# Expert results scaled by their gates and summed in memory by accumulating scatters, in a two-layer transformer with experts

## The diff under test

- `results` (two rows per token) is replaced by three tables `sums0` to `sums2` with one row per token, one for each round. SP clears all three from an input of zeros during attention block 0.
- The gates go to memory (`gates`) at the end of each routing. Inside the loop POOL gathers the 128 gates of each tile, four bytes per row, and ACT multiplies the result by them in its copy to `YS`.
- The scatters add to memory. A scatter waits until the one before it has landed.
- The combine loads 2 MB and is one addition per piece. Token rows are laid out by partition in the rows stored, the lists and the loads.
- In block 1 the quarters 2 and 3 of the combine and the normalisation of quarters stand at other places in DVE's and POOL's order.
- Routing without a preceding combine makes the logits after all blocks' transposes.

```diff
+            for sums in g.sums_dram:
+                sp.dma_start(sums.rearrange("(p t) d -> p (t d)", p=P), dram["zeros"].partition_broadcast(P)).then_inc(g.sums_cleared, 16)
...
-        rows = g.rows_dram.rearrange("(t p) d -> p t d", p=P)
+        rows = g.rows_dram.rearrange("(p t) d -> p t d", t=NT)
...
+            sp.wait_ge(g.gate_values, 2 * k)
+            for n in range(2):
+                sp.dma_start(g.gates_dram[NT * P * n:NT * P * (n + 1), :].rearrange("(p t) o -> p (t o)", t=NT), g.GATE[n][:]).then_inc(g.gates_stored, 16)
...
-                if b:
-                    logits(pe, b - 1)
-            logits(pe, BLOCKS - 1)
+                if b and gathered:
+                    logits(pe, [b - 1])
+            logits(pe, [BLOCKS - 1] if gathered else range(BLOCKS))
...
+def gather_gates(pool, g, j):
+    pool.indirect_dma_start(g.GS[:, j % XSLOTS:j % XSLOTS + 1], None, g.gates_dram, bass.IndirectOffsetOnAxis(ap=g.GIDX[:, j:j + 1], axis=0)).then_inc(g.gs_loaded[j % XSLOTS], 16)
...
-        for n in range(2):
-            at = (NT * n + first) * P
-            sp.dma_start(g.places[q][:, n, t:t + end - first, :], g.y_dram[at:at + (end - first) * P, :].rearrange("(t p) d -> p t d", p=P)).then_inc(g.g_loaded[k], 16)
+        rows = g.sums_dram[r][0:NT * P, :].rearrange("(p t) d -> p t d", t=NT)
+        sp.dma_start(g.places[q][:, 0, t:t + end - first, :], rows[:, first:end, :]).then_inc(g.g_loaded[k], 16)
...
-            dve.wait_ge(g.g_loaded[k], (r + 1) * 32)
-            for t in range(first, end):
-                last = dve.scalar_tensor_tensor(X[:, t, :], g.places[q][:, 0, t - QT * q, :], g.GATE[0][:, t:t + 1], X[:, t, :], ALU.mult, ALU.add)
-            step(last)
-            for t in range(first, end):
-                last = dve.scalar_tensor_tensor(X[:, t, :], g.places[q][:, 1, t - QT * q, :], g.GATE[1][:, t:t + 1], X[:, t, :], ALU.mult, ALU.add)
+            dve.wait_ge(g.g_loaded[k], (r + 1) * 16)
+            last = dve.tensor_tensor(X[:, first:end, :], g.places[q][:, 0, first - QT * q:end - QT * q, :], X[:, first:end, :], ALU.add)
...
-                if j >= 2:
-                    landed(j - 2)
+                if j >= 1:
+                    landed(j - 1)
                 pool.wait_ge(g.y_ready, base + j + 1)
-                pool.indirect_dma_start(g.y_dram, bass.IndirectOffsetOnAxis(ap=g.SIDX[:, j:j + 1], axis=0), g.YS[:, j % XSLOTS, :], None).then_inc(g.y_stored[j % XSLOTS], 16)
+                pool.indirect_dma_start(g.sums_dram[r], bass.IndirectOffsetOnAxis(ap=g.SIDX[:, j:j + 1], axis=0), g.YS[:, j % XSLOTS, :], None, compute_op=ALU.add).then_inc(g.y_stored[j % XSLOTS], 16)
+                if j + XSLOTS < TILES:
+                    gather_gates(pool, g, j + XSLOTS)
...
+            pool.wait_ge(g.gates_stored, (r + 1) * 32)
+            for j in range(XSLOTS):
+                gather_gates(pool, g, j)
+            pool.wait_ge(g.sums_cleared, 3 * 16)
...
-                act.activation(g.YS[:, slot, :], O[c % 2][:, 0:D], ACT.Copy).then_inc(g.y_ready, 1)
+                act.wait_ge(g.gs_loaded[slot], (slot_use(i, c, slot) + 1) * 16)
+                act.activation(g.YS[:, slot, :], O[c % 2][:, 0:D], ACT.Copy, scale=g.GS[:, slot:slot + 1]).then_inc(g.y_ready, 1)
...
-            for q in range(QUARTERS):
+            for q in range(2):
                 quarter_root(pool, g, 0, q)
...
+                if turn in (1, 2):
+                    quarter_root(pool, g, 0, turn + 1)
...
-                quarter_normalised(dve, g, 0, q)
...
             combined(0)
+            quarter_normalised(dve, g, 0, 0)
...
-                if turn < QUARTERS - 1:
-                    combined(turn + 1)
+                if turn == 0:
+                    combined(1)
+                    quarter_normalised(dve, g, 0, 1)
...
+                if turn in (2, 3):
+                    quarter_normalised(dve, g, 0, turn)
+                if turn in (1, 2):
+                    combined(turn + 1)
```

More of the change, by code:

```diff
@@ L1229, in moe_layer @@
         g.IDX, g.SIDX, g.EXP = ab("IDX", [P, TILES], I32), ab("SIDX", [P, TILES], I32), ab("EXP", [P, TILES], I32)
+        g.GIDX, g.GS = ab("GIDX", [P, TILES], I32), ab("GS", [P, XSLOTS])
         if layer == 0:
@@ L1300, in route_constants @@
 def route_constants():
-    rows = [np.tril(np.ones((E, E))).reshape(-1), E - np.arange(E), np.arange(P), np.arange(TILES), NT * P + 1 + np.arange(TILES) % 2]
+    rows = [np.tril(np.ones((E, E))).reshape(-1), E - np.arange(E), np.arange(P), np.arange(TILES)]
     same = np.tile(np.concatenate(rows), (P, 1))
-    token = np.arange(NT)[None, :] * P + np.arange(P)[:, None] + 1
-    return np.concatenate([same, token], axis=1).astype(np.float32)
+    token = np.arange(P)[:, None] * NT + np.arange(NT)[None, :] + 1
+    spare = np.tile(NT * P + 1 + np.arange(P)[:, None], (1, TILES))
+    return np.concatenate([same, spare, token], axis=1).astype(np.float32)
 PLACE_STEPS = 8, 3
@@ L1317, in route_tokens @@
     first_load = layer == 1 or turn == 0
+    gathered = layer == 0 and turn == 1
     FC = 4
@@ L1352, in spread, with logits @@
         return col.unsqueeze(2).broadcast_to(each)
-    def logits(pe, b):
+    def logits(pe, blocks):
         for c in range(KC):
[L1356 to L1362, removed]
+            for b in blocks:
+                R.wait_drained(pe, ("zT", b, c))
+                if b == 0 and c == 0:
+                    pe.wait_ge(g.rwn_ready, layer + 1)
+                    R.wait_free(pe, ("lg",))
+                last = pe.matmul(R.bank(("lg",))[rows_of(b), :], g.RWN[:, c, :], g.ZNT[:, c, BT * P * b:BT * P * (b + 1)], start=(c == 0), stop=(c == KC - 1))
+        if blocks[-1] == BLOCKS - 1:
             R.filled(last, ("lg",))
@@ L1405, in gates @@
         step(dve.reciprocal(g.TMAX[:], g.TMAX[:]))
-        for n in range(2):
-            step(dve.tensor_tensor(g.GATE[n][:], g.SUMS[:, n, :], g.TMAX[:], ALU.mult))
+        if layer == 1:
+            for n in range(2):
+                dve.tensor_tensor(g.GATE[n][:], g.SUMS[:, n, :], g.TMAX[:], ALU.mult).then_inc(g.gate_values, 1)
         if layer == 0:
+            for n in range(2):
+                step(dve.tensor_tensor(g.GATE[n][:], g.SUMS[:, n, :], g.TMAX[:], ALU.mult))
             step(dve.tensor_tensor(g.TOP[:], g.GATE[0][:], g.GATE[1][:], ALU.add))
@@ L1412, in gates @@
             for n in range(2):
-                step(dve.tensor_tensor(g.GATE[n][:], g.GATE[n][:], g.TOP[:], ALU.mult))
+                dve.tensor_tensor(g.GATE[n][:], g.GATE[n][:], g.TOP[:], ALU.mult).then_inc(g.gate_values, 1)
     def place_pairs(dve, step):
@@ L1477, in make_lists @@
             R.wait_drained(dve, ("index", n))
-        step(dve.tensor_tensor(g.ROWS1[:], g.ROWS1[:], g.ROW1[:], ALU.add))
+        step(dve.scalar_tensor_tensor(g.GIDX[:], g.ROWS1[:], 1.0, g.ROW1[:], ALU.subtract, ALU.add))
         step(dve.scalar_tensor_tensor(g.SIDX[:], g.ROWS1[:], 1.0, g.NONE[:], ALU.subtract, ALU.add))
@@ L1882, in _ @@
                     scatter(j - SCATTER_LAG)
-            landed(TILES - 2)
             landed(TILES - 1)
@@ L2594, in build @@
         g.xs_loaded = [sem(f"xs_loaded{n}") for n in range(XSLOTS)]
+        g.gs_loaded = [sem(f"gs_loaded{n}") for n in range(XSLOTS)]
+        g.gate_values, g.gates_stored, g.sums_cleared = sem("gate_values"), sem("gates_stored"), sem("sums_cleared")
         g.y_stored = [sem(f"y_stored{n}") for n in range(XSLOTS)]
@@ L2600, in build @@
         g.rows_dram = nc.dram_tensor("rows", (NT * P, D), F32, kind="Internal").ap()
-        g.y_dram = nc.dram_tensor("results", (2 * NT * P + 2, D), F32, kind="Internal").ap()
+        g.sums_dram = [nc.dram_tensor(f"sums{r}", ((NT + 1) * P, D), F32, kind="Internal").ap() for r in range(3)]
+        g.gates_dram = nc.dram_tensor("gates", (2 * NT * P, 1), F32, kind="Internal").ap()
         with ExitStack() as weights:
@@ L2785, in layouts @@
     m["route"] = route_constants()
+    m["zeros"] = np.zeros((NT + 1) * D, f)
     m["earlier"] = mybir_bf16(np.stack([np.triu(np.ones((P, P), f), 1), np.ones((P, P), f)], axis=1))
```

## What the kernel has to compute

```python
# layer 0, LOOPS = 2 rounds
for _ in range(LOOPS):
    z_norm = _rmsnorm(z, norm_w)
    scores = softmax(z_norm @ router_w)
    topk_vals, topk_idx = top_k(scores, 2)
    topk_vals = topk_vals / (sum(topk_vals) + EPS)
    for e in range(8):
        mixed = mixed + flat_cw[:, e:e + 1] * _swiglu(flat_z, w1[e], w3[e], w2[e])
    z = z + mixed
# layer 1, one round, with biases and a shared expert
y = einsum('etd,te->td', outs, gate_dense)      # outs: 8 experts, two gates per token
z = (silu(xt @ ws1.T + bs1) * (xt @ ws3.T + bs3)) @ ws2.T + bs2
x = _layernorm(x + (y + z))
```

## Where the time went without the edit

| what | value |
|---|---|
| time, median of 3 | 1467.94 us (1463.52 to 1473.27) |
| the profiled execution's own time | 1465.05 us |
| its span in the trace | 1463.2 us |
| PE busy | 1236.6 us (85%) |
| DVE busy | 804.2 us (55%) |
| ACT busy | 532.6 us (36%) |
| POOL busy | 481.9 us (33%) |
| DMA traffic | 87.34 MB |

### Profiler output for the unedited kernel

How to read it: one execution, slowest core, us unless ns; L and a number is a source line. 1 busy time by engine, 2 the same in 40 slices (tenths; PEclk the granted TensorE clock), 3 DMA queues, 4 the chain that set the end, 5 groups by cost and what they waited for, 6 DMA issues and landing times. The chain is left out here.

```text
span 1463.2 us, 27803 instructions
## 1 busy us (share of the span) xinstructions
PE 1236.6 (85%) x10137; PEld 985.7 (67%) x10138; DVE 804.2 (55%) x1694; ACT 532.6 (36%) x1034; POOL 481.9 (33%) x554
## 2 busy tenths in 40 slices
PE   4769989986599999549999995499999969999990
PEld 3645555553599999529999984277777735569980
DVE  5588888873533333363333327647778845125447
ACT  1446777644222222252222221234543422104440
POOL 2245444523244333124443320111223210017751
PEclk9979999998699999769999997799999999999995
DMA  6000000006411111322311113000000034002225
GB/s 219 23 1 2 2 2 2 2 29 240 172 46 50 47 47 43 129 76 64 100 50 47 47 32 130 1 9 9 15 9 9 2 107 174 0 26 90 90 75 172
DMA packets 47204, 87.34 MB, mean 60 GB/s; under 512 B 7481, under 2 KB 30802, under 8 KB 45842
## 3 DMA queue, kind: packets, MB, share of 16 engines
q1 hardware_dynamic: 29618, 46.70, 9.2%
q0 software_dynamic: 11408, 31.74, 6.9%
q10 hardware_dynamic: 6096, 7.77, 1.5%
HBM read 62.47 MB, written 23.72 MB: 59 GB/s over the span
## 5 line engine op out<-in xcount | busy, mean ns | idle before, releaser
L2036 PE MATMUL psum<-ROWS_T,PLACE_G 128*128 128x128 f32 x3120 | 372.6, 278 | 1.9 <-DVE PLACE_G L1973 1.9
L2036 PEld LDWEIGHTS psum<-ROWS_T,PLACE_G 128*128 128x128 f32 x3120 | 362.7, 194 | 2.9 <-ACT ROWS_T L1920 1.3
L1871 POOL DMA_INDIRECT results<-YS,SIDX x117 | 122.4, 1046 | 273.3 <-ACT YS L1945 257.9
L1983 DVE TENSOR_TENSOR HH<-psum,SLT 128x512 f32<-128x512 f32 x78 | 54.0, 692 | 254.2 <-PE psum L2036 254.2
L1748 POOL DMA_INDIRECT XS<-rows,IDX x117 | 117.6, 1005 | 184.8 <-DVE IDX L1472 108.6
L2048 PE MATMUL psum<-EXPERTS,HH 128*128 x624 | 147.3, 380 | 0.0
L1945 ACT ACTIVATE YS<-psum 128x256 f32<-128x256 f32 x117 | 44.9, 383 | 263.5 <-PE psum L2048 263.5
L437 DVE TENSOR_REDUCE MX<-psum 128x4 f32<-128x1024 f32 (+1 forms) x96 | 112.9, 1218 | 22.8 <-PE psum L264 14.4
L2048 PEld LDWEIGHTS psum<-EXPERTS,HH 128*128 128x128 f32 x624 | 112.9, 191 | 12.1
L1973 DVE COPY PLACE_G<-EXPERTS 128x2048 f32 x78 | 97.3, 1250 | 28.5 <-issue 27.1
L1932 ACT ACTIVATE SLT<-psum 128x512 f32<-128x512 f32 x78 | 46.6, 597 | 88.3 <-PE psum L2036 88.3
(11 more groups left out here) (383 smaller groups left out, 2253.3 us busy)
## 6 DMA issues: line engine op xcount, KB each, us to landing
EXPERTS<-in_wa SPq DMA_DIRECT2D x8, 1024.0 KB, 10.8
EXPERTS<-in_wb SPq DMA_DIRECT2D x8, 512.0 KB, 8.8
rows<-SHARED ACTq DMA_DIRECT2D x8, 512.0 KB, 6.2
WA<-in_wa SPq DMA_DIRECT2D x8, 512.0 KB, 8.8
X<-in_x SPq DMA_DIRECT2D x8, 256.0 KB, 11.0
EXPERTS<-in_ctxT SPq DMA_DIRECT2D x8, 256.0 KB, 2.7
SHARED<-results SPq DMA_DIRECT2D x4, 512.0 KB, 8.2
PLACE_J<-results SPq DMA_DIRECT2D x4, 512.0 KB, 8.7
```

Source lines behind the costliest of these rows:

```text
L1871: pool.indirect_dma_start(g.y_dram, bass.IndirectOffsetOnAxis(ap=g.SIDX[:, j:j + 1], axis=0), g.YS[:, j % XSLOTS, :], None).then_inc(g.y_s ...
L1983: dve.tensor_tensor(g.HH[:, c % 2, :, :].rearrange("p f t -> p (f t)"), H3[c % 2][:, 0:FH], g.SLT[:, c % 2, :, :].rearrange("p f t -> p (f ...
L2036: last = pe.matmul(bank[:, P * f:P * (f + 1)], g.WCUR[:, c % 2, n, FH * half + P * f:FH * half + P * (f + 1)], g.ROWS_T[:, c % 2, n, :], s ...
```

## On the chip

New time over old: 1.022, so slower.

The changed kernel takes 1502.84 us (median of 4 executions, 1496.48 to 1507.71), the kernel before 1470.2 us (median of 4). The ratio is 1.022, with a 95% interval of 1.0192 to 1.0248: it is slower by about 33 us. The profiled execution of the changed kernel took 1507.71 us, the longest of its four, with a span of 1505.9 us, while the one before took 1465.05 us with 1463.2. So the two traces differ by 42.7 us, 10 us more than the medians.

The account below looks back on a forecast made before the run. The prediction took POOL's issue of three indirect DMAs to bound layer 1's loop. Its terms, 35 + 5 + 3 - 21, gave 22 us more, 1490 us, range 1465 to 1525.

Parts of the forecast that it names:

- POOL becomes the bound of layer 1's loop: Layer 1's loop: three indirect DMAs with gaps need 4.0 us of POOL per tile, against scatters 2.87 us apart before.
- the landing of the scatter before: Layer 1's loop: landing, 2.8 us from issue, is covered by the two gathers behind it unless adding lengthens it past 3.7 us.
- The loop and its end: Layer 1's loop: about 35 us more for 35 of the 39 tiles, and 5 us more at its end.
- its own 4.0 us: Layer 1's loop: POOL's time per tile for three indirect DMAs with their gaps, with a scatter of 1.19 us.
- The adding scatter was priced like the plain one: Layer 1's loop: an adding scatter was taken to cost POOL 1.19 us.
- the price of a gate gather: Tile loops: a gate gather costs POOL what a row gather costs, about 1.0 us, since both make 128 row descriptors.
- The end of the loop: Layer 1's loop: the last four scatters have no gathers between them and go one landing apart, 5 us more.
- The combines give back 21 us: Combines: one addition replaces two multiply-adds per quarter; kernel's end 8 us and first load 1, layer 0's rounds 8, block 1 4.
- the combine between layer 0's rounds: Combine between layer 0's two rounds: it should give back 8 us.
- Block 1: Block 1: the first quarters of the combine there should give back 4 us.
- Storing the gates costs 3 us, clearing nothing: Routings: storing the gates costs some 3 us in three routings; clearing the tables is hidden behind attention.
- Layer 0's loops, which were to hide the third DMA: Layer 0's two loops: scatters are 5.3 us apart at the loop's end, so both should hide the third DMA.

## Afterwards

### Why the kernel got slower, and where the prediction held

**The main cause.** The kernel got slower because layer 1's tile loop, which PE bounded at 2.87 us per tile before, now takes 4.65 us per tile, and the stage from its first transpose to the first load of the combine 194.6 us in place of 119.1. With plain scatters, without gate gathers in the loops and with two scatters in flight, but with all the rest of the change, the same stage took 118.7 us and the kernel 1421.56 us. Two bounds of the same height hold the loop. One is POOL's issue time: an adding scatter of 1.63 us, a gate gather of 0.99, a row gather of 0.95 and three gaps of 0.30 us make 4.5 us. The other is the serial chain of scatters, each of which waits for the one before: 3.8 us to landing and up to 0.76 us until the next starts make 4.6 us. Taking the gate gathers away alone changed nothing (1503.03 us, the stage 191.2 us), letting two scatters fly alone left 4.54 us per tile (1481.94 us, 176.6 us), and both together brought 3.27 us per tile (1443.68 us, 134.2 us).

The wait has a reason. The Trainium skill, in "DMA: Bandwidth & Descriptors", "Rules for kernel authors", says that an adding DMA reads its destination and writes it later, with nothing to hold the bytes in between, and that beside another access of the same bytes one has to wait for the earlier DMA's semaphore. No run here shows a lost addition, since all keep scatters to one table apart. Nor does every scatter here share bytes with the one before: a token's two experts differ, so two tiles of one expert hold different tokens, and only between tiles of different experts can a token's row come twice. The kernel waits at every tile, and no run left those other waits out.

The Trainium skill, in "DMA: Bandwidth & Descriptors", "Anatomy of one DMA — SWDGE (gpsimd) path", puts most of a DMA's fixed cost of about 2 us into the confirmation that the last byte has landed. The traces show less than that split: of the 2.4 us to landing of a plain scatter POOL's own issue was 1.0, of the 3.8 us of an adding one 1.6, and what the other 1.4 and 2.2 us consist of they don't show.

**Slower, because POOL becomes the bound of layer 1's loop: right, but half of it.** POOL's three DMAs alone hold the loop at 4.5 us per tile, and that was the step that decided the sign; the landing of the scatter before, which was called covered, holds it as high. The forecast of 1490 us (1465 to 1525) held the measured 1502.84.

**The size of it: too small by half.** The loop and its end were priced at 40 us, and measured 75.5. The sum took 1.0 us more per tile on 35 tiles, though its own 4.0 us in place of 2.87 is 1.13, or 40 us for the loop alone. Two terms were off. The adding scatter was priced like the plain one, at 1.19 us, and took 1.63 in the loop; the trace of the kernel before had no adding DMA to read this from. With plain scatters the interval was 3.96 us, as good as the 4.0 that had been forecast, the stage took 164.2 us and the kernel 1468.09. So the price of a gate gather was right, and the adding alone, in POOL's time and in landing, accounts for 30 us of the stage. The second term is the landing of a scatter, for which the next one waits: it was to be hidden as long as it stayed under 3.7 us. It was 3.8 us, and the limit was wrong as well, since another 0.72 to 0.76 us pass before the next scatter starts. That showed where only landings stand between scatters: 4.6 us apart when they add, 3.2 us when they don't. The end of the loop was priced at 5 us; from the start of the fourth-last scatter to the landing of the last it took 17.3 us, against 9.9 before, which is 7.4 more.

**The combines give back 21 us: too small by half, the other way.** The end of the kernel became 10.3 us shorter (8 and 1 forecast) and the combine between layer 0's rounds 6.8 us (8 forecast), so the step from two multiply-adds to one addition was sized well. Block 1 became 26.2 us shorter where 4 were forecast. The prediction left out the step in which the quarters move. Before, DVE took up a quarter of the combine, some 8 us with its normalisation, ahead of the maxima that PE waited for, and PE stood idle for 7.1 us; later POOL's root of the last quarter, which waits for the same work of DVE, stood ahead of the masks that PE waited for, and PE stood idle for 12.6 us. So it was busy for 33.7 us of 57 at the start of block 1; in the changed kernel it was busy for 51.6 us of them. With the old places on DVE and POOL put back alone the kernel took 1522.86 us, and 15.7 of the 26.2 us were gone; how they divide between the two engines no run shows. Where the other 10.5 us lie shows between the kernel before and that run: 3.6 us before block 1's first transposes, where the first quarter is loaded and added, and 4.3 us in the two stalls, which are 2.2 us shorter each since a quarter's addition takes DVE 1.2 us and not 3.3. Another 4.7 us have nothing to do with the combine: in layer 1's routing, where the logits now come after all transposes, it took 9.6 us from the first transpose to the logits (9.8 in the changed kernel) and 14.3 before. That step of the change the prediction left out too, and no run put it back alone. The rest of the stage took about 2 us more than before.

**Storing the gates costs 3 us, clearing nothing: about right.** From the logits to the loop, the stretch that holds the storing, the three routings took 21.2, 20.5 and 101.6 us before and 22.6, 21.2 and 102.9 after, about 3.5 us more in all; that it is the storing no run shows. The first logits came at 364.1 us before, and at 362.6 to 365.9 us in the changed kernel and its six variants, all with the clearing, which costs nothing that stands out of that scatter. Layer 0's loops, which were to hide the third DMA, have 5.5 us per tile and did hide it: only their last scatters are late, and from the last result in `YS` to the first load of the combine 7.5 us pass in place of 4.3 in both. The stages got 2.3 and 4.3 us longer, where nothing was forecast.

**The errors cancelled in part, and the total inside its range is partly luck.** In the traces the stages that got longer lost 86 us where 43 were forecast, and those that got shorter gave back 43 where 21 were forecast, the most of the surplus from steps that the prediction didn't consider; the median ended 13 us above the forecast. A total that falls inside its range doesn't show that its terms were right.

### What to carry to other kernels

Before adding a DMA to a loop, sum the issue time of the engine that issues it, with gaps, and compare it with the loop's interval at its tightest stage: a gather of 4 bytes per row cost its issuer here as much as one of 1 KB per row. Then price the serial chain separately, start to start and not only to landing, and price both again with the new kind of DMA; where the two stand at one height, an experiment that removes only one will wrongly acquit it, so remove both. And work in a combine that feeds a pipeline should be placed behind whatever the pipeline's other engines wait for at that moment, on every engine that has a part in it: the same work of DVE and POOL at another place was worth 16 to 20 us here.

### What the runs showed of the hardware

- An indirect scatter that adds in memory (128 rows of 1 KB) took POOL 1.55 us at the shortest against 0.97 us for a plain one, and landed after 3.8 us against 2.4. In two runs that differ in the adding alone, both with two scatters in flight and without gate gathers in the loops, the software queue moved 31.75 MB in 23,024 packets when they add and in 11,792 when they don't, and its packets took 13.0% against 6.7% of the 16 DMA engines' span.
- In the changed kernel a gather of 4 bytes per row cost POOL 0.99 us and one of 1 KB per row 0.95 us (medians), and in layer 1's loop they landed after 2.3 and 2.9 us.
- Between two indirect DMAs POOL had a gap of 0.30 us even when it waited for nothing, and at the loop's end a scatter that waited for the landing of another started 0.72 to 0.76 us after it.
